# Border values through one ScalarE copy and three GpSimd copies, inverses turned earlier, two image products set apart, one filler more

## The chip, the cores and the metric

The program runs on all 8 NeuronCores of one Trainium2 chip. Each core does the whole network for one image of the batch; the cores do not talk to each other. The metric is device time in microseconds (us) of the slowest core. A profiled execution gives in addition the span of every core, from its first to its last instruction.

Engine names are those of the profile: PE is TensorE (PEld its weight loads), DVE is VectorE, ACT is ScalarE, POOL is GpSimd, SP is SyncE, which only issues DMAs here.

## The reference, cut to what matters

Input: `x` of shape (8, 16, 16, 192) in fp32. Four layers follow one another; each core sees one (16, 16, 192) image, 256 tokens.

```
def block(x):                                  # layers L0 and L3, different weights
    xn = layernorm(x) * g + b
    xw = pad 16x16 to 28x28 with zeros, cut into 4 windows of 14x14
    q, k, v = split(xw @ qkv_w + qkv_b)        # 12 heads of 16
    attn = q * 0.25 @ k.T + rel_h + rel_w      # 196 keys in each window
    out  = softmax(attn) @ v
    x1 = x + crop(out @ proj_w + proj_b)
    return x1 + gelu(layernorm(x1) @ w1 + b1) @ w2 + b2

def L1(x):  # gated bottleneck of 12 hidden channels
    xn = layernorm(x); h = xn @ W1 + b1
    return x + (h * sigmoid(1.702 * h)) @ W2 + b2

def L2(x):  # spectral mixing
    xf = rfft2(x); o1 = relu(complex block product of the kept modes, w1, b1)
    o2 = softshrink(complex block product(o1, w2, b2), 0.01)
    return irfft2(o2) + x

out = block_L3(L2(L1(block_L0(x))))
```

(The gate's exact form in L1 is shortened here; the kernel's line 1047 and 1056 have it.) Of the four windows only the first is full. The other three hold 28, 28 and 4 real tokens, and all their other keys and values are those of zero tokens, that is the biases.

## The kernel before, in words

The program is written engine by engine: one list of instructions for each of PE, ACT, DVE, POOL and SP, in program order, tied by semaphores. No scheduler reorders anything. An engine that waits for a semaphore holds up all that stands behind it in its own list.

**Attention** (functions of `attention_block`, called for L0 and for L3). Work goes in 16 units, two to a pair; `PAIRS` (line 49) lists the pairs. Units 0 to 7, 10, 11, 14 and 15 are heads in the full window ("full"), units 8, 9 and 12, 13 ("borders", "last_borders") hold the queries of the three border windows of all heads. For each unit: PE makes scores (`scores`, lines 541, 547, 558), DVE takes the negated row maximum (780), ACT the exponential with its sum (953, two ACTIVATE and two read-accumulator instructions), for border units DVE and POOL multiply by the inverse sum (785), PE transposes the probabilities (`transposes`, 578), ACT or DVE copies them to SBUF (`save_pt`, 376; ACT takes units 0, 2, 4, 6, 8, 10, 13, 14), and PE multiplies by the values (`outputs_full` 604, `outputs_border` 619, `outputs_corner` 633). The full window's inverse sums are spread out by POOL (`widen_pool`, 808), turned by PE (`turn_inverse`, 594), copied by ACT (`copy_inverse_act`, 823) and multiplied in by DVE (830, 838). The order of PE is written out by hand in `attention_pe` (649 to 685). Scores of a pair from the third on wait for the exponentials of two pairs before (line 536).

**Values.** `v_win[keys, n, head, ...]` has n = 0, 1 for the two halves of the full window and n = 2, 3, 4 for the border windows, n = 5 for bias rows alone. `fill_values_pool` (393) first fills n = 2 to 5 with the value bias; in L0 it waits for the DMA of `along` (`vectors_along_channels`). PE computes the border tokens' values into PSUM bank 5 (`border_values_pe`, 493), at partitions 0, 32 and 64. `border_values_act` (939 to 945) waits for the product and for the four fills, then copies three pieces of 28, 28 and 4 rows, each to partitions 0 and up of `v_win`; it stands in ACT's list after the exponentials of unit 3 and ahead of `save_pt` of unit 0 (lines 961 to 964). PE waits for all three copies (661) ahead of `outputs_full(pe, 0, 0)`, which writes bank 5.

**POOL's list in attention**: border keys, value fills (in L3 the fills stand much earlier), border queries (`border_queries_pool`, 434, three copies), `widen_pool` 0, four border multiplications, `widen_pool` 1 (`late_pool`, 812).

**L1 and L2** (functions `bottleneck` and `fourier`). PE makes the forward DFT of x (1123), the hidden product (1030), its DFT (1036) and its transposes (1040); `add_to_spectrum` (1064) adds the hidden part to the spectrum, two mixing layers follow (1098 to 1101) with ACT copies between, DVE shrinks (1168, 1171), PE transposes the spectrum in two channel halves (1144), DVE copies them (1174), and PE makes the inverse DFT (1151). `add_to_image` (1069) opens the two PSUM banks of the image (one per tile of 128 tokens) with the bottleneck's product. `keep_warm(n, bank)` (188) issues n matmuls of 128x128 on a tile of zeros, whose result nobody reads; they are called fillers below, and each leaves two records in the trace.

Of the kernel before, what the change touches and what calls it, by code (L numbers as in the profile page):

```python
# [111 lines left out]
def build(nc, a, out):  # L112
    with ExitStack() as ctx:
        def sb(name, shape):
            return ctx.enter_context(nc.sbuf_tensor(name, shape, F32))
# [30 lines left out]
        values, beside = v_parts[:, :, :, 0:4:3, :], v_parts[:, :, :, 1:3, :]  # L146
        neg_max = sb("neg_max", [128, RING, 2])
# [133 lines left out]
        def attention_block(L, first, stored):  # L281
# [367 lines left out]
            def attention_pe(pe):  # L649
# [11 lines left out]
                pe.wait_ge(border_v_saved, 3)  # L661
# [3 lines left out]
                scores(pe, 6)  # L665
                pair_transposes(pe, 4)
                outputs_full(pe, 0, 1)
                pe.wait_ge(q_ready, len(Q_ORDER))
                turn_inverse(pe, 0)
                scores(pe, 7)  # L670
                pair_transposes(pe, 5)
                outputs_border(pe, 0, 1)
# [139 lines left out]
            def late_pool(pool):  # L812
                border_queries_pool(pool)
                widen_pool(pool, 0)
                for u in BORDERS:
                    normalise_border(nc.gpsimd.tensor_scalar, pool, u, 1)
                widen_pool(pool, 1)
# [121 lines left out]
            def border_values_act(act):  # L939
                act.wait_ge(v_product, 2)  # L940
                act.wait_ge(values_filled, 4)
                for w in range(1, WINDOWS):
                    rows = slice(32 * (w - 1), 32 * (w - 1) + REAL[w])
                    nc.scalar.copy(values[0:REAL[w], w + 1],
                                          ps[rows, V_BANKS[1], 0:C].rearrange("k (a e d) -> k a e d", e=2, d=HD)).then_inc(border_v_saved, 1)
# [50 lines left out]
        def bottleneck():  # L996
# [22 lines left out]
            def pe_part(pe, spectrum_of_x, dft):  # L1019
# [21 lines left out]
                mm.then_inc(hid_turned, 1)  # L1041

# [32 lines left out]
        def fourier(x_ready, add_to_spectrum, add_to_image):  # L1075
# [50 lines left out]
            def pe_part(pe):  # L1126
# [11 lines left out]
                for c in range(2):  # L1138
                    if c == 1:
                        for t in range(TILES):  # L1140
                            add_to_image(pe, t, ps[:, Y_BANKS[t], 0:C])
                    pe.wait_ge(shr, c + 1)
                    for k in range(3):
                        mm = nc.tensor.transpose(ps[0:MH, T_BANKS[c], k * CH:(k + 1) * CH],
                                                 spec2[:, c, k * MH:(k + 1) * MH], start[0:CH, 0:CH])
                    mm.then_inc(tr, 1)
                keep_warm(2, IDLE_BANK)
# [251 lines left out]
```

## Time and profile before

| what | value |
|---|---|
| median of 3 runs | 121.95 us (121.74, 121.95, 123.12) |
| the profiled execution's own time | 122.99 us |
| its span on the slowest core (core 1) | 121.2 us |
| spans of the eight cores | 118.7 to 121.2 us |
| PE busy | 113.2 us, 93% of the span |
| ACT, DVE, POOL busy | 73.3 us (61%), 65.8 us (54%), 39.9 us (33%) |
| chain that ended last | PE 59%, ACT 12%, DVE 11%, SP's queue 8%, DMA 4% |

The page of the profile describes one core, the slowest. In its map of 40 slices each digit is the busy share of some 3 us; the line PEclk shows, in the same slices, which share of TensorE's full clock was granted. The chain is followed back from the last instruction, at each step to what released it. Timelines list instructions in order of time, with runs of the same kind merged; in square brackets is the idle time before and who ended it.

### The profile page before, as it was taken

What the parts mean: (1) busy time and instruction counts of PE and PEld (TensorE: products, weight loads), DVE (VectorE), ACT (ScalarE), POOL (GpSimd) and SP (SyncE); (2) the same over time, 40 slices, a digit from 0 to 9 for tenths busy, and PEclk for the clock granted to TensorE, in tenths of its full rate; (3) what the DMA queues carried; (4) which work ended last, traced back from release to release, by engine and by line L of the source; (5) the groups of instructions that cost most, each with busy time, mean ns of one, the idle gap of its engine ahead of it and who ended that gap; (6) DMA issues with size and microseconds to landing.
All of it is one profiled execution on the core that took longest, in us unless ns stands there. A gap on an engine that the chain in (4) does not pass through costs nothing.

```text
span 121.2 us, 3367 instructions; the slowest of 8 cores (118.7 to 121.2 us)
## 1 busy us (share of the span) xinstructions
PE 113.2 (93%) x1306; PEld 91.2 (75%) x1306; DVE 65.8 (54%) x181; ACT 73.3 (61%) x229; POOL 39.9 (33%) x107
## 2 busy tenths in 40 slices
PE   6989999699999999999899988999999999999991
PEld 6878896466687789867388787898767678778980
DVE  5844577759775930074203574336787977591011
ACT  4228797999795393434521017728999978547330
POOL 8899805016340195038400001580102552000000
PEclk9999999999999999999977999999999999999999
DMA  3518289600069911296000000000000000000001
GB/s 94 117 38 149 79 74 276 184 0 0 5 148 201 183 44 33 51 240 193 4 0 0 0 0 0 5 0 5 3 0 5 0 0 5 3 5 0 0 0 65
DMA packets 6685, 6.70 MB, mean 55 GB/s; under 512 B 711, under 2 KB 5964, under 8 KB 6670
## 3 DMA queue, kind: packets, MB, share of 16 engines
q1 hardware_dynamic: 6478, 6.37, 23.2%
q8 instruction: 10, 0.16, 0.6%
q10 hardware_dynamic: 192, 0.12, 0.5%
q14 instruction: 5, 0.04, 0.1%
HBM read 6.29 MB, written 0.20 MB: 54 GB/s over the span
## 4 chain that ended last, share of the span: by engine, by line
PE 59%; ACT 12%; DVE 11%; SPq 8%; DMA 4%; issue 3%; POOL 1%; ACTq 0%; POOLq 0%
PE ps L578 10%; PE ps L710 9%; SPq L196 8%; PE ps L703 6%; ACT probs L953 5%; DMA vectors_along_channels<-in_along 4%; PE ps L604 4%; PE ps L541 4%; PE ps L1098 2%; PE ps L558 2%; DVE L_ln_stats L222 2%; PE ps L619 2%; ACT xnT L265 2%; DVE x_n L248 2%; PE ps L258 2%
## 5 line engine op out<-in xcount | busy, mean ns | idle before, releaser
L953 ACT ACTIVATE probs<-ps,neg_max 112x196 f32<-112x196 f32 (+1 forms) x64 | 26.7, 455 | 0.8 <-DVE neg_max L780 0.8
L780 DVE TENSOR_REDUCE neg_max<-ps 112x2 f32<-112x392 f32 (+1 forms) x32 | 16.7, 559 | 5.1 <-PE ps L541 3.6
L578 PE MATMUL ps<-constants_and_vectors,probs 112*98 112x112 f32 (+1 forms) x128 | 16.6, 268 | 0.5 <-ACT probsT L376 0.4
L578 PEld LDWEIGHTS ps<-constants_and_vectors,probs 112*98 112x98 f32 (+1 forms) x128 | 12.2, 127 | 4.7 <-issue 3.1
L953 ACT ACTIVATION_READ_ACCUMULATOR probs<-ps,neg_max 112x1 f32 (+1 forms) x64 | 15.2, 237 | 0.0
L191 PE MATMUL ps<-idle_operand 128*128 128x128 f32 x86 | 13.1, 299 | 1.0 <-DVE idle_operand L1306 1.0
L191 PEld LDWEIGHTS ps<-idle_operand 128*128 128x128 f32 x86 | 12.1, 213 | 1.0 <-DVE idle_operand L1306 1.0
L201 ACT ACT_TABLE_LOAD x9 | 11.5, 1283 | 1.3 <-PEq L1390 1.2
L710 PE MATMUL ps<-xnT,L_w 96*128 96x256 f32 x48 | 11.9, 383 | 0.2
L541 PE MATMUL ps<-k_pair,q_pair 64*112 64x196 f32 x96 | 10.8, 345 | 0.0
L897 DVE TENSOR_TENSOR x_res<-x_res,ps 128x192 f32<-128x192 f32 x4 | 1.4, 354 | 17.0 <-PE ps L703 17.0
L376 DVE COPY probsT<-ps 98x448 f32<-98x448 f32 (+1 forms) x16 | 9.9, 632 | 0.9 <-PE ps L578 0.9
L975 ACT ACTIVATE hT<-ps,constants_and_vectors 128x256 f32<-128x256 f32 x12 | 5.7, 471 | 7.4 <-PE ps L710 7.4
L710 PEld LDWEIGHTS ps<-xnT,L_w 96*128 96x128 f32 x48 | 8.8, 189 | 1.4 <-ACT xnT L265 0.6
L376 ACT COPY probsT<-ps 98x448 f32<-98x448 f32 (+1 forms) x16 | 8.8, 560 | 1.4 <-PE ps L578 1.3
L229 ACT ACTIVATE L_ln_std<-L_ln_moments,epsilon 128x1 f32<-128x1 f32 x8 | 2.3, 294 | 12.1 <-DVE L_ln_moments L224 12.1
L541 PEld LDWEIGHTS ps<-k_pair,q_pair 64*112 64x112 f32 x96 | 7.6, 172 | 2.6 <-issue 1.5
L703 PE MATMUL ps<-L_w,hT 128*128 128x192 f32 x48 | 9.5, 330 | 0.0
L785 POOL TENSOR_SCALAR probs<-probs,border_inv 128x196 f32<-128x196 f32 x8 | 7.2, 903 | 6.3 <-DVE border_inv L790 6.0
L265 ACT ACTIVATE xnT<-ps,constants_and_vectors 96x128 f32<-96x128 f32 x10 | 4.5, 454 | 7.7 <-PE ps L258 7.7
L703 PEld LDWEIGHTS ps<-L_w,hT 128*128 128x128 f32 x48 | 8.2, 189 | 0.8 <-ACT hT L975 0.4
L388 POOL COPY k_pair<-constants_and_vectors 32x1176 f32<-32x1176 f32 (+1 forms) x8 | 7.3, 915 | 0.9 <-DVE x_n L248 0.5
(122 smaller groups left out, 194.5 us busy)
## 6 DMA issues: line engine op xcount, KB each, us to landing
L_w<-in_L_conv_mlp_w SPq DMA_DIRECT2D x4, 576.0 KB, 7.3
k_pair<-in_key_onehot SPq DMA_DIRECT2D x6, 98.0 KB, 3.9
L_w_qkv<-in_L_qkv SPq DMA_DIRECT2D x2, 192.0 KB
L_w_proj<-in_L_proj SPq DMA_DIRECT2D x2, 192.0 KB, 4.1
L_rel_pos<-in_L_rel_pos SPq DMA_DIRECT2D x15, 24.5 KB, 2.1
L_w_qkv<-in_L_qkv SPq DMA_DIRECT2D x2, 144.0 KB, 3.1
vectors_along_channels<-in_along SPq DMA_DIRECT2D x1, 288.0 KB, 4.8
dft<-in_dft SPq DMA_DIRECT2D x1, 288.0 KB
```

The costliest lines, as they stand in the source:

```text
L191: nc.tensor.matmul(ps[:, bank, 0:128], idle[:, :], idle[:, :], start=True, stop=True)
L196: queue.dma_start(dst, src).then_inc(done, 16)
L201: nc.scalar.activation(unused[:, n:n + 1], epsilon[:, 0:1], function)
L376: copy(probsT[:, u, 0:cols], PT[u][:, 0:cols]).then_inc(pt_saved[by_vector(u)], 1)
L388: nc.gpsimd.tensor_copy(k_pair[rows, slots, 1:WINDOWS, :].rearrange("c s w k -> c s (w k)"), k_bias[rows, 0:n].rearrange("c (s o) -> c s o ...
L541: mm = nc.tensor.matmul(S[bank][0:QHALF, t, :], q_pair[rows, par, slot, QHALF * t:QHALF * t + QHALF], k_pair[rows, slot, 0, :], start=True ...
L578: mm = nc.tensor.transpose(PT[u][:, at:at + q], probs[0:q, u % RING, t, HALF * k:HALF * k + HALF], start[0:q, 0:q])
L703: return nc.tensor.matmul(ps[:, Y_BANKS[t], 0:C], hT[:, f, 128 * t:128 * t + 128], w2[:, f, :], start=f == 0, stop=f == FT - 1)
L710: mm = nc.tensor.matmul(ps[:, H_BANKS[f % 3], 0:TOK], w1[:, k, 128 * f:128 * f + 128], xnT[0:CH, k, :], start=k == 0, stop=k == 1)
L780: nc.vector.tensor_reduce(neg_max[0:rows, u % RING, :], S[s_bank(u)][0:rows, :, :], AXX, ALU.max, negate=True).then_inc(max_done, 1)
L785: op(probs[:, u % RING, t, :], probs[:, u % RING, t, :], border_inv[:, u % RING, t:t + 1], None, ALU.mult).then_inc(border_ready[t], 1)
L953: ex = nc.scalar.activation(probs[0:rows, u % RING, t, :], S[s_bank(u)][0:rows, t, :], ACT.Exp, bias=neg_max[0:rows, u % RING, t:t + 1], a ...
```

## The change

Five edits:

1. ACT copies rows 0 to 67 of the border value product to a new SBUF tile `border_v` in one instruction and no longer waits for the value fills. POOL places the three pieces from there into `v_win`, behind the border queries. `border_v_saved` is 1 after ACT's copy and 4 after POOL's last.
2. PE waits for 1 instead of 3 ahead of `outputs_full(pe, 0, 0)`, and for 4 ahead of `outputs_border(pe, 0, 1)`.
3. `turn_inverse(pe, 0)` stands ahead of the transposes of pair 4 (the border units 8 and 9) instead of behind `outputs_full(pe, 0, 1)`.
4. In L1, one filler into bank 1 is added behind the transposes of the hidden tile.
5. In L2, `add_to_image` of tile 1 moves behind the second half's spectrum transposes, in place of two fillers there.

```
+        border_v = sb("border_values_by_window", [68, C])
...
-                pe.wait_ge(border_v_saved, 3)
+                pe.wait_ge(border_v_saved, 1)
                 outputs_full(pe, 0, 0)
                 scores(pe, 5)
                 pair_transposes(pe, 3)
                 scores(pe, 6)
+                pe.wait_ge(q_ready, len(Q_ORDER))
+                turn_inverse(pe, 0)
                 pair_transposes(pe, 4)
                 outputs_full(pe, 0, 1)
-                pe.wait_ge(q_ready, len(Q_ORDER))
-                turn_inverse(pe, 0)
                 scores(pe, 7)
                 pair_transposes(pe, 5)
+                pe.wait_ge(border_v_saved, 4)
                 outputs_border(pe, 0, 1)
...
             def late_pool(pool):
                 border_queries_pool(pool)
+                border_values_pool(pool)
+                pool.wait_ge(border_v_saved, 4)
                 widen_pool(pool, 0)
...
             def border_values_act(act):
                 act.wait_ge(v_product, 2)
-                act.wait_ge(values_filled, 4)
+                nc.scalar.copy(border_v[:, :], ps[0:68, V_BANKS[1], 0:C]).then_inc(border_v_saved, 1)
+
+            def border_values_pool(pool):
+                pool.wait_ge(values_filled, 4)
+                pool.wait_ge(cols_ready, 3)
                 for w in range(1, WINDOWS):
-                    rows = slice(32 * (w - 1), 32 * (w - 1) + REAL[w])
-                    nc.scalar.copy(values[0:REAL[w], w + 1],
-                                          ps[rows, V_BANKS[1], 0:C].rearrange("k (a e d) -> k a e d", e=2, d=HD)).then_inc(border_v_saved, 1)
+                    p = 32 * (w - 1)
+                    pool.wait_ge(border_v_saved, w)
+                    nc.gpsimd.tensor_copy(values[0:REAL[w], w + 1],
+                                          border_v[p:p + REAL[w], :].rearrange("k (a e d) -> k a e d", e=2, d=HD)
+                                          ).then_inc(border_v_saved, 1)
...
                 mm.then_inc(hid_turned, 1)
+                keep_warm(1, 1)
...
                     if c == 1:
-                        for t in range(TILES):
-                            add_to_image(pe, t, ps[:, Y_BANKS[t], 0:C])
+                        add_to_image(pe, 0, ps[:, Y_BANKS[0], 0:C])
...
                     mm.then_inc(tr, 1)
-                keep_warm(2, IDLE_BANK)
+                add_to_image(pe, 1, ps[:, Y_BANKS[1], 0:C])
                 pe.wait_ge(sT, 2)
```

## Rows read from the trace of the kernel before

**Rows 1.** The page, core 1: busy time by engine, and the granted clock in 40 slices.

```profile
PE 113.2 (93%) x1306; PEld 91.2 (75%) x1306; DVE 65.8 (54%) x181; ACT 73.3 (61%) x229; POOL 39.9 (33%) x107
...
PEclk9999999999999999999977999999999999999999
```

**Rows 2.** Spans and granted clock of the cores.

```profile
core 0: 121.1 us, clock 0.986
core 1: 121.2 us, clock 0.986
...
core 3: 119.4 us, clock 1.000
```

**Rows 3.** Timeline of PE, core 1, L0: start, duration, what, idle before.

```profile
20.17 0.97 PE L578 MATMUL ps<-constants_and_vectors,probs 112*98 112x112 f32 x8
...
22.42 0.94 PE L578 MATMUL ps<-constants_and_vectors,probs 112*98 112x112 f32 x8 [0.43 <-ACT probsT L376]
24.06 0.57 PE L558 MATMUL ps<-k_pair,q_cols 64*32 64x196 f32 x16 [0.69 <-ACT probs L953]
```

**Rows 4.** Timeline of ACT, core 1, L0.

```profile
20.74 0.98 ACT L944 COPY v_win<-ps 28x192 f32<-28x192 f32 x3 [0.78 <-POOL v_win L397]
21.74 0.53 ACT L376 COPY probsT<-ps 98x448 f32<-98x448 f32 x1
```

**Rows 5.** Timeline of POOL, core 1, L0.

```profile
19.45 1.20 POOL L397 COPY v_win<-vectors_along_channels 98x192 f32<-98x192 f32 x4 [4.12 <-DMA vectors_along_channels<-in_along]
...
20.87 0.34 POOL L441 COPY q_corner<-q_pair 128x12 f32<-128x12 f32 x2
```

**Rows 6.** Timeline of PE, core 0, L0.

```profile
20.96 0.97 PE L578 MATMUL ps<-constants_and_vectors,probs 112*98 112x112 f32 x8
...
23.91 0.57 PE L558 MATMUL ps<-k_pair,q_cols 64*32 64x196 f32 x16 [0.23 <-ACT probs L953]
```

**Rows 7.** Timeline of ACT, core 1, L3: saves of units 0 and 10.

```profile
87.89 0.53 ACT L376 COPY probsT<-ps 98x448 f32<-98x448 f32 x1
...
99.14 0.53 ACT L376 COPY probsT<-ps 98x448 f32<-98x448 f32 x1 [0.65 <-PE ps L578]
```

**Rows 8.** Timeline of PE, core 1, L3.

```profile
87.26 0.97 PE L578 MATMUL ps<-constants_and_vectors,probs 112*98 112x112 f32 x8
...
90.20 0.57 PE L558 MATMUL ps<-k_pair,q_cols 64*32 64x196 f32 x16 [0.21 <-ACT probs L953]
...
95.31 1.28 PE L578 MATMUL ps<-constants_and_vectors,probs 128*98 128x128 f32 x8
...
97.32 0.41 PE L594 MATMUL ps<-constants_and_vectors,inverse_by_head_columns 112*128 112x112 f32 x2
...
98.51 0.97 PE L578 MATMUL ps<-constants_and_vectors,probs 112*98 112x112 f32 x8
```

**Rows 9.** Timeline of POOL, core 1, L3: border units 8 and 9.

```profile
93.66 1.80 POOL L785 TENSOR_SCALAR probs<-probs,border_inv 128x196 f32<-128x196 f32 x2
```

**Rows 10.** Timeline of PE, core 1, L1 and L2.

```profile
59.36 1.18 PE L1064 MATMUL ps<-L_hid_spectrum,L_weights 13*96 13x288 f32 x4 [0.31 <-DVE L_hid_spectrum L1058]
...
66.91 0.91 PE L1069 MATMUL ps<-L_weights,L_hid_T 13*128 13x192 f32 x4
67.76 0.45 PE L1144 MATMUL ps<-constants_and_vectors,mixed 96*96 96x96 f32 x3
...
68.75 2.22 PE L1151 MATMUL ps<-spectrum_T,idft 96*128 96x192 f32 x12
```

**Rows 11.** Timeline of DVE, core 1, L2.

```profile
67.00 0.45 DVE L1171 TENSOR_TENSOR mixed<-ps,clipped 96x288 f32<-96x288 f32 x1
...
68.25 0.45 DVE L1174 COPY spectrum_T<-ps 96x288 f32<-96x288 f32 x1 [0.42 <-PE ps L1144]
```

**Rows 12.** Stretches of cores 1 and 3: length, busy times, granted clock, DMA.

```profile
61.71:66.31 4.60, 4.60 (x20) 3.77 (x19) 0.74 (x2) 0.81 (x2) 0.00 (x0) 0.63 0.00 0
...
61.52:64.45 2.93, 2.93 (x21) 2.45 (x20) 0.74 (x2) 0.81 (x2) 0.00 (x0) 1.00 0.00 0
```

## The prediction

> **What bounds the kernel now.** I read the page first. TensorE is busy 93% of the span, and no other engine reaches two thirds [rows 1]; the chain of waits gives PE 59% of its length. So an edit pays only where it closes an idle moment of PE, or where it makes PE itself faster. The clock line shows the one place where PE is slow: two slices of forty at 0.7 [rows 1], the 21st and 22nd, that is 60.6 to 66.7 us, in L2. The spans of the cores come next [rows 2]. Core 1 (121.2 us) and core 0 (121.1) are slowest, both with a mean clock of 0.986; core 3 takes 119.4 at 1.000, and the other five are no slower than it. The stretches explain the difference [rows 12]: the two mixing layers take 4.60 us on core 1 at a mean granted clock of 0.63, and 2.93 us on core 3 at 1.00. With the two levels 0.50 (1.2 GHz) and 1.00 (2.4 GHz) a mean of 0.63 is some 3.4 of the 4.60 us at the low one. The fall costs 1.67 us. Cores 0 and 1 have it, the other six do not, with the same program.
>
> Then the timelines of attention, for the waits that the change touches. In L0 of core 1 ACT waits 0.78 us for the value fills, which POOL could not start before the DMA of the biases landed at 19.4 [rows 4, 5]. PE then waits 0.43 for ACT's save of unit 0 and 0.69 for the exponentials of unit 5 [rows 3]. On core 0, where that DMA came early, PE starts the same scores after 0.23 us of idling [rows 6], and in L3 of core 1 after 0.21 [rows 8].
>
> **Against which time.** The profiled execution took 122.99 us for a span of 121.2, so 1.8 lie around the span. Without the fall of the clock its slowest cores would be at 121.1 - 1.67 = 119.4 (core 0), 119.5 (core 1) and 119.4 (core 3), 121.2 us in all. The three runs are 121.74, 121.95 and 123.12: the third looks like the profiled one, the other two lie 0.5 to 0.75 above what I work out without a fall. I sum in the profiled execution and carry that remainder openly.
>
> **Border values, ACT's side.** Three copies in 0.98 us become one of 68 rows. One third of that row is 0.33; a copy's time here hardly depends on its rows, so I take 0.33 and ACT is free 0.65 us earlier in each block, and 0.78 more on core 1 in L0. But what stands next in ACT's list is the save of unit 0, which needs PE's transposes. How long that takes is seen where ACT demonstrably waits: transposes start at 98.51, the save at 99.14, that is 0.63 later [rows 7, 8]. In L3 the first transposes start at 87.26; adding 0.63 gives 87.89, which is where the save starts today [rows 7, 8]. The three copies end just as the transposes do. So in L3 the gain is 0 (bounds: nothing, and at best PE's idling before the scores at 90.20, 0.21 and with the modelled tail of the matmul before it some 0.3, an estimate). In L0 of core 1 transposes start at 20.17 [rows 3], the save could start at 20.80 and starts at 21.74 [rows 4]: 0.94 us. Then PE's order is as in L3, where the scores follow the first transposes by 90.20 - 87.26 = 2.94: 20.17 + 2.94 = 23.11 instead of 24.06, **0.95 us on core 1**. On core 0 the same distance is already 23.91 - 20.96 = 2.95 [rows 6]: **0** there, and so on every core on which the biases come in time.
>
> **Border values, POOL's side.** POOL places three pieces behind the border queries. Nearest rows: 0.30 for one of the four fills, 0.17 for a small corner copy [rows 5]; I take 0.3 and a handover each, 1.1 us. In L0 of core 1 the queries end at 21.21, so the values lie ready at about 22.3. Queued behind them on POOL is the spreading of the inverses, which waits for the exponentials of unit 7, and those come after the scores of pair 4 have begun in either version (23.11 at the earliest in L0). The first reader of the values, `outputs_border(0, 1)`, stands in PE's list behind even the transposes of pair 5, which start at 98.51 in L3 [rows 8], 11 us after the first transposes. Cost 0; without that cover it would be the 1.1 us. `outputs_full(0, 0)` now waits for ACT's copy alone, which is over before the save of unit 0.
>
> **Inverses ahead of the border transposes.** PE does the same two transposes, 0.34 us from start to next start [rows 8], at another place. POOL spreads the inverses ahead of the row at 93.66 [rows 9], the border transposes start at 95.31 [rows 8], so no wait is added. Nor is one removed: POOL's second border multiplication ends at 95.46 [rows 9], and unit 9's transposes are the second half of the row at 95.31, from 95.95 on [rows 8]. The saves of units 8 and 9 come up to 0.34 later against PE; ACT idles 0.65 some 3 us behind them [rows 7], which takes that up. 0 (bounds: a gain of 0.05, and a loss of the 0.34 per block if that slack is used otherwise).
>
> **Image products apart.** Both products take 0.85 us, from 66.91 to 67.76 [rows 10]. The second spectrum transposes stand behind them, while their operand is done at 67.00 + 0.45 = 67.45 [rows 11]. A handover from DVE to PE takes 0.05 (68.25 + 0.45 = 68.70, PE starts at 68.75 [rows 10, 11]). With one product PE is free at 67.33, so the transposes start at 67.50 instead of 67.76, and all behind them moves by **0.26 us, on every core**. The other product (0.42) then fills 67.9 to 68.35 and the inverse DFT starts at 68.49. It replaces two fillers of 0.44. Bounds: 0, if the product delays the inverse DFT after all, and 0.26.
>
> **The filler.** PE idles 0.31 us before 59.36 [rows 10], until DVE has copied the hidden spectrum. One filler of 0.22 fits in; it delays nothing. Its effect can only be on the clock, and the trace cannot price that: cores 0 and 1 fell soon after, core 3 with the same gap did not. Bounds: 0 and the whole 1.67 us on cores 0 and 1. I take the whole, since the stretch behind that gap was undecided between cores, and PE will be busier in it than on any of the eight.
> The Trainium skill, "TensorE: Matmul & The Clock Gate", in "What's actually happening", says that half clock is the default and that recent activity of the array releases it. By that rule the filler works for the full clock, and taking two fillers out of L2 works against it; the trace agrees as far as only the stretch with gaps and small products fell.
>
> **Sum.** Core 0: 121.1 - 1.67 - 0.26 = 119.2. Core 3: 119.4 - 0.26 = 119.1. Core 1: 121.2 - 0.95 - 1.67 - 0.26 = 118.3. Slowest 119.2, plus 1.8: 121.0 us for an execution like the profiled one. From the median instead: 121.95 - 0.26 = 121.7 if the unexplained 0.5 to 0.75 stays, less if it was a late bias DMA as on core 1. I take the middle, **121.3 us**, own range 120.5 to 121.8.
>
> **Rivals.** *ACT's time is PE's time.* If ACT can use its 0.65 us after all, PE's 0.3 of idling goes in each block: 121.3 - 0.6 = 120.7. For it: in L0 and L3 alike PE waits for ACT there [rows 3, 8]. Against it: the sum 87.26 + 0.63. 17%.
> *The filler does not hold the clock.* Core 0 still falls: 121.1 - 0.26 + 1.8 = 122.65 us in such executions. For it: one added filler against a fall that began only two microseconds behind the gap, with PE working; the fall shows in one of three runs and in the profiled one, so it reaches the median only if it becomes common. 18%.
> *The clock falls in a new place (slower).* PE now idles from 67.33 to 67.50, two fillers of L2 are gone, and soon after comes L3's layer norm, where PE idles again. If PE drops to 1.2 GHz there, the price is like that of the fall seen, 1.67 us, on any core: 121.3 + 1.67 = 123.0, and 124.3 if the old fall stays too. It decides as soon as one of eight cores has it in most executions. Against it: fillers around L3's norm remain, and the granted clock was 1.00 there on all cores. 10%.
> My forecast has the rest, 55%.
>
> **How the numbers follow.** A measurement of this kernel tells about 1% from no change: under 120.73 is faster, over 123.17 slower. Of the forecast I put 15 points under 120.73 (the late DMA was in the median, and its remainder goes too) and 40 within; the first rival's 17 count as faster, the second's 18 as within 1%, the third's as 7 slower and 3 within. Faster 0.32, same 0.61, slower 0.07. The range goes from 120.3, below the first rival, to 122.8, above the second; it leaves out most of the third rival and the low tail.
>
> **What would show it.** In the trace after: the distance from the first transposes to the third pair's scores is 2.94 us in both blocks on every core; ACT idles about 0.65 before the save of unit 0 in L3 (a save starting under 0.6 after the transposes would prove the first rival); POOL's three copies end near 22.3; inverse transposes before 95.3 without idling; spectrum transposes 0.26 earlier against the shrink, with a PE gap under 0.2; a granted clock of 1.00 on all cores from 55 to 70 us. The prediction is wrong if the clock still falls near 62 us, if it falls elsewhere, or if the slowest span without a fall is not near 119.

## The result, and the profile after

The changed kernel takes **120.37 us** (median of seven runs, 120.21 to 127.93), the kernel before 121.95 on the same chip (median of seven, 121.19 to 123.12). The ratio is 0.987, with an interval of 0.982 to 0.991. Medians in this document take in all executions, while ratios leave out the slow ones (over 1.5% above the fastest of the same kernel, or with one die over 1% longer than the other at a lower clock), such as the 127.93, in which one core shows a mean clock of 0.855 and three others 0.951. The forecast was 121.3, in a range of 120.3 to 122.8; the time lies at its lower edge and under the forecast's own range of 120.5 to 121.8. The change is 1.58 us, where 0.65 was forecast.

The page of the kernel after, its slowest core, with the lines that answer to [rows 1]:

```profile
PE 111.5 (94%) x1304; PEld 90.4 (76%) x1304; DVE 65.4 (55%) x181; ACT 72.0 (61%) x225; POOL 41.9 (35%) x113
...
PEclk9999999999999999999999999999999999999999
```

PE's busy time fell by 1.7 us and the slices at 0.7 are gone. Spans and granted clock of the cores:

```profile
core 0: 118.3 us, clock 1.000
core 1: 118.0 us, clock 1.000
core 2: 118.6 us, clock 0.999
...
core 7: 118.6 us, clock 1.000
```

No core runs at 0.986 as cores 0 and 1 did in [rows 2]. 120.37 less the span of 118.6 leaves 1.8 around it, as before.

Where the time went is read by cutting each core's span at points that both kernels pass on PE, and taking the distances from start to start (us):

| Stretch on PE | before | after |
|---|---|---|
| L0: first transposes to the scores of pair 4 | 2.95; core 1: 3.89 | 2.93 to 2.95 |
| L0 and L3, each: those scores to the corner outputs | 12.04 to 12.05 | 11.71 to 11.73 |
| L1: mixing layers to the first spectrum transposes | 4.17; cores 0 and 1: 5.85 | 4.17 to 4.18 |
| L2: first spectrum transposes to the inverse DFT | 2.19 to 2.23 | 1.97 to 1.98 |
| L3: relative positions to the first transposes | 10.13 to 10.15; cores 0, 1: 10.45, 10.41 | 10.14 to 10.26 |
| L3: first transposes to the scores of pair 4 | 2.94 to 2.96 | 2.94 to 2.95 |
| L3: corner outputs to the projection | cores 0, 1: 2.06; others 2.23 to 2.33 | 2.30 to 2.32 |

Every other stretch between these is equal to within 0.02, except that core 6 before waited 0.23 longer ahead of L0's first transposes (10.37 against 10.14), and that the start of attention scatters between cores in both (10.03 to 10.94). For core 0 the sum of the differences, in the order of the table and with the start of its attention 0.17 earlier, is -0.01 - 0.66 - 1.68 - 0.21 - 0.31 - 0.02 + 0.26 - 0.17 = -2.8 us: from 121.1 to 118.3. Three terms are those of the prediction: the clock, the image product, the border values (core 1 alone). One is not: **0.33 us in each attention block, on all eight cores**, where the prediction had 0.

**Border values.** Timeline of ACT after, core 2, L3 (start, duration, what, idle before):

```profile
84.38 0.32 ACT L945 COPY border_values_by_window<-ps 68x192 f32<-68x192 f32 x1
85.35 0.53 ACT L377 COPY probsT<-ps 98x448 f32<-98x448 f32 x1 [0.65 <-PE ps L579]
```

Timeline of PE after, core 2, L3 (the last three rows belong to the next paragraph):

```profile
84.72 0.97 PE L579 MATMUL ps<-constants_and_vectors,probs 112*98 112x112 f32 x8
...
87.67 0.57 PE L559 MATMUL ps<-k_pair,q_cols 64*32 64x196 f32 x16 [0.21 <-ACT probs L963]
...
92.77 0.41 PE L595 MATMUL ps<-constants_and_vectors,inverse_by_head_columns 112*128 112x112 f32 x2
93.02 1.04 PE L579 MATMUL ps<-constants_and_vectors,probs 128*98 128x128 f32 x8
93.99 0.87 PE L605 MATMUL ps<-probsT,v_win 98*32 98x196 f32 x16
```

ACT's copy takes 0.32 (0.33 forecast) and ACT then idles the 0.65 it saved. The save of unit 0 starts 85.35 - 84.72 = 0.63 behind the transposes, the distance the prediction took from [rows 7, 8], and PE waits the same 0.21 before the scores. In L0 core 0 of this execution got its biases at 19.54, about when core 1 did in [rows 5]; that is 1.25 ahead of this core's first transposes (20.79), against 0.72 there, so the wait that is avoided here is smaller. POOL on that core, and under it PE:

```profile
19.54 1.21 POOL L398 COPY v_win<-vectors_along_channels 98x192 f32<-98x192 f32 x4 [3.51 <-DMA vectors_along_channels<-in_along]
...
21.43 1.12 POOL L953 COPY v_win<-border_values_by_window 28x192 f32<-28x192 f32 x3
26.58 0.52 POOL L810 COPY inverse_by_head_columns<-inv 112x128 f32<-112x128 f32 x2 [4.03 <-DVE inv L798]
```

```profile
23.73 0.57 PE L559 MATMUL ps<-k_pair,q_cols 64*32 64x196 f32 x16 [0.21 <-ACT probs L963]
```

POOL places the three pieces in 1.12 us, from 21.43 to 22.55 (forecast: 1.1 us, ready at 22.3), and then idles 4 us, so its side costs nothing. PE waits 0.21, not the 0.69 of [rows 3].

**Inverses.** In the PE rows above the border transposes now take 93.99 - 93.02 = 0.97 from start to next start; in [rows 8] they took 96.52 - 95.31 = 1.21, and the inverse transposes behind them another 0.34 (now 0.25). Together 1.22 instead of 1.55. The weight loads show why, before (core 1, L3), and under it after (core 2):

```profile
95.31 0.39 PEld L578 LDWEIGHTS ps<-constants_and_vectors,probs 128*98 128x98 f32 x4 [0.33 <-issue]
95.94 0.39 PEld L578 LDWEIGHTS ps<-constants_and_vectors,probs 128*98 128x98 f32 x4 [0.24 <-issue]
...
97.32 0.20 PEld L594 LDWEIGHTS ps<-constants_and_vectors,inverse_by_head_columns 112*128 112x128 f32 x2 [0.31 <-issue]
```

```profile
92.77 0.20 PEld L595 LDWEIGHTS ps<-constants_and_vectors,inverse_by_head_columns 112*128 112x128 f32 x2 [0.33 <-issue]
92.93 0.88 PEld L579 LDWEIGHTS ps<-constants_and_vectors,probs 128*98 128x98 f32 x8
```

Before, the eight loads come as two groups of four with a hole of 0.24 us between them; after, all eight come in one piece. The hole is a wait of PE that its own row hides, since eight transposes with a hole stand there as one row of 1.28 us. The transposes of unit 9 write the PSUM bank that DVE's save of unit 7 empties (line 572 waits for it). That save, before (core 1) and after (core 2):

```profile
95.22 0.61 DVE L376 COPY probsT<-ps 98x448 f32<-98x448 f32 x1
```

```profile
92.68 0.61 DVE L377 COPY probsT<-ps 98x448 f32<-98x448 f32 x1
```

Before it ends at 95.83, 0.5 behind the start of the transposes, and the second group starts at 95.94. After, the transposes start at 93.02 and the save ends at 93.29, while unit 8's four transposes still run: the inverse transposes have filled the wait. Besides, the loads idle 0.31 to 0.33 where these transposes follow a product (at 95.31 and 97.32 before, at 92.77 after). This is no fixed price: ahead of the last inverse transposes of the same block (102.86) no idling is listed. Where the inverses stand directly ahead of the border transposes there is one such change less: the loads at 92.93 follow without idling, 0.09 ahead of their own transposes, whereas behind a product the loads and the first transpose start together (95.31 both times).
The Trainium skill, "Perfetto Trace Analysis", in "Tensor Engine Instruction (MATMUL, LD_WEIGHTS)", says that the end of a PE instruction is estimated by the profiler and not observed. The trace agrees: the row of 1.28 us shows no idling, and the weight loads of the same 1.21 us do.

**Image product.** Timeline of PE after, core 2, L1 and L2, and under it DVE:

```profile
58.54 0.39 PE L192 MATMUL ps<-idle_operand 128*128 128x128 f32 x2
59.01 1.18 PE L1075 MATMUL ps<-L_hid_spectrum,L_weights 13*96 13x288 f32 x4
...
64.89 0.59 PE L1080 MATMUL ps<-L_weights,L_hid_T 13*128 13x192 f32 x2
65.48 0.45 PE L1154 MATMUL ps<-constants_and_vectors,mixed 96*96 96x96 f32 x3
65.87 0.59 PE L1080 MATMUL ps<-L_weights,L_hid_T 13*128 13x192 f32 x2
66.48 2.22 PE L1161 MATMUL ps<-spectrum_T,idft 96*128 96x192 f32 x12
```

```profile
64.97 0.45 DVE L1181 TENSOR_TENSOR mixed<-ps,clipped 96x288 f32<-96x288 f32 x1
```

The shrink ends at 65.42 and the second spectrum transposes start at 65.48. They are 65.48 - 64.97 = 0.51 behind its start; in [rows 10, 11] it was 67.76 - 67.00 = 0.76. The gain is 0.25. The added filler, the two records at 58.54, closes most of the gap of 0.31 ahead of the hidden products. The stretch behind it, core 2 (length, busy times of PE, PEld, DVE, ACT, POOL, granted clock, DMA):

```profile
57.80:64.10 6.30, 6.07 (x34) 4.15 (x33) 1.33 (x4) 2.27 (x6) 0.69 (x2) 1.00 0.00 0
```

It has the full clock here and on the other seven.

### The profile page after: what moved, and what is told of

Read it like the earlier page. It is cut to its first block, busy times and chain, and to the rows that moved or that the text cites. A ratio compares the mean times of both kernels' runs of the same rounds, so it can differ in the third digit from the quotient of the medians.

```text
span 118.6 us, 3367 instructions; the slowest of 8 cores (117.7 to 118.6 us)
## 1 busy us (share of the span) xinstructions
PE 111.5 (94%) x1304; PEld 90.4 (76%) x1304; DVE 65.4 (55%) x181; ACT 72.0 (61%) x225; POOL 41.9 (35%) x113
## 4 chain that ended last, share of the span: by engine, by line
PE 72%; DVE 10%; ACT 8%; SPq 4%; issue 3%; DMA 2%; ACTq 0%
PE ps L579 10%; PE ps L712 9%; PE ps L542 7%; PE ps L513 6%; PE ps L705 6%; PE ps L605 4%; SPq L197 4%; PE ps L476 3%; ACT probs L963 3%; PE ps L486 2%; PE ps L559 2%; DMA L_rel_pos<-in_L_rel_pos 2%; DVE L_ln_stats L223 2%; PE ps L620 2%; ACT xnT L266 2%
## 5 line engine op out<-in xcount | busy, mean ns | idle before, releaser
L579 PE MATMUL ps<-constants_and_vectors,probs 112*98 112x112 f32 (+1 forms) x128 | 16.1, 267 | 0.0
L192 PE MATMUL ps<-idle_operand 128*128 128x128 f32 x84 | 13.7, 313 | 1.0 <-DVE idle_operand L1316 1.0
L192 PEld LDWEIGHTS ps<-idle_operand 128*128 128x128 f32 x84 | 12.6, 227 | 1.1 <-DVE idle_operand L1316 1.0
```

Source lines behind the costliest of these rows:

```text
L192: nc.tensor.matmul(ps[:, bank, 0:128], idle[:, :], idle[:, :], start=True, stop=True)
L579: mm = nc.tensor.transpose(PT[u][:, at:at + q], probs[0:q, u % RING, t, HALF * k:HALF * k + HALF], start[0:q, 0:q])
```

## The experiments

Four questions: why the inverse move pays, whether the filler holds the clock, what the late biases cost, and whether ACT's time is worth something elsewhere. Times are medians; the ratio is to the kernel before, measured beside it, with its interval. "A fall" is an execution in which some core shows a mean clock of 0.986 or less; in the mixing layers of the kernel before it cost 1.68 us. That mean alone does not say where in the span the clock fell. The kernel after and the runs below were not all measured at the same time or on the same chip, so differences of 0.2 or less between their medians say little.

**The inverses back behind the border transposes** (all else as after).

```diff
                 scores(pe, 6)
-                pe.wait_ge(q_ready, len(Q_ORDER))
-                turn_inverse(pe, 0)
                 pair_transposes(pe, 4)
                 outputs_full(pe, 0, 1)
+                pe.wait_ge(q_ready, len(Q_ORDER))
+                turn_inverse(pe, 0)
                 scores(pe, 7)
```

> The changed kernel with the inverse's transposes of quad 0 back behind outputs_full(0, 1). Theory A: in the kernel before, PE stood still inside the transposes of pair 4, since unit 9's transposes need the PSUM bank that VectorE's save of unit 7 was still reading (that save ends at 95.83, PE goes on at 95.94); the move lets the inverse's 0.34 us run in that hole, so undoing it costs 0.31 to 0.33 us in each block, 0.65 in all: about 121.0 us, and the distance from the scores of pair 4 to the corner outputs goes from 11.72 back to 12.05 us in both blocks. Theory B (as I predicted: no wait there, the gain between the mixing layers and the end is chance of DMA timing): no difference, 120.4, distance 11.7.

Measured: 120.89 us, ratio 0.990 [0.987, 0.994]. Pair 4's scores to the corner outputs take 12.04 to 12.06 in both blocks on every core. PE, core 2, L3:

```profile
93.70 1.28 PE L579 MATMUL ps<-constants_and_vectors,probs 128*98 128x128 f32 x8
94.92 0.87 PE L605 MATMUL ps<-probsT,v_win 98*32 98x196 f32 x16
95.72 0.41 PE L595 MATMUL ps<-constants_and_vectors,inverse_by_head_columns 112*128 112x112 f32 x2
96.06 0.92 PE L542 MATMUL ps<-k_pair,q_pair 64*112 64x196 f32 x8
```

The 1.28 is back. So the 0.33 per block belongs to the move alone, not to ACT's copy or to POOL's new work. The median is worse by 0.52, the stretches say 0.66. Four of the eight cores here also lack a loss of 0.25 us that all eight have after (last section), which could be the difference.

**DVE's save of unit 7 ahead of the maximum of unit 11** (in the kernel before, inverses not moved).

```diff
+                    if pair == 5:
+                        save_pt(nc.vector.tensor_copy, dve, 2 * pair - 3)
                     maxima_dve(dve, 2 * pair + 1)
-                    save_pt(nc.vector.tensor_copy, dve, 2 * pair - 3)
+                    if pair != 5:
+                        save_pt(nc.vector.tensor_copy, dve, 2 * pair - 3)
```

> The kernel before with VectorE's save of unit 7 ahead of its maximum of unit 11; nothing else changes. It tells apart what held unit 9's transposes (95.94 in the trace before). Theory A (the bank of unit 7's probabilities, freed by that save): the save ends near 94.74 + 0.61 = 95.35 instead of 95.83, unit 9's transposes follow unit 8's without a hole, and the distance from the scores of pair 4 to the corner outputs falls from 12.05 to about 11.7 us in both blocks, as in the changed kernel, without moving the inverse. The exponential of unit 11 comes 0.5 later, which ScalarE's idling before unit 10's save takes up. About 0.65 us faster than before. Theory B (GpSimd's border multiplication of unit 9 held them): the hole stays, 12.05 us.

Measured: 122.25 us, ratio 0.998 [0.992, 1.004]. Five of ten executions have a fall; the median of the others is 121.31, that of the kernel before beside it, also without falls, 121.57. The weight loads on core 2, L3:

```profile
93.63 0.83 PEld L578 LDWEIGHTS ps<-constants_and_vectors,probs 128*98 128x98 f32 x8 [0.33 <-issue]
94.64 0.49 PEld L604 LDWEIGHTS ps<-probsT,v_win 98*32 98x32 f32 x16 [0.18 <-issue]
```

One group of eight: with the bank empty in time the hole is gone, and the transposes take 94.64 - 93.63 = 1.01 instead of 1.21. The hole was therefore a wait for DVE and not for POOL's multiplication of the border probabilities, which this edit doesn't touch. But the whole distance falls only to 11.95 to 11.98, by 0.08: the maximum of unit 11 comes later, its exponentials by 0.29, and 0.12 is given back between two later groups of transposes, which start 99.02 - 97.94 = 1.08 apart instead of 100.78 - 99.82 = 0.96. The wait was real, and 0.12 of the 0.20 came back later; that the later exponentials are why is argued and not shown.

**The inverses between the scores of pair 7 and the transposes of pair 5** (else as after): the border transposes have their wait again, but the inverses still stand ahead of transposes.

```diff
-                pe.wait_ge(q_ready, len(Q_ORDER))
-                turn_inverse(pe, 0)
                 pair_transposes(pe, 4)
                 outputs_full(pe, 0, 1)
                 scores(pe, 7)
+                pe.wait_ge(q_ready, len(Q_ORDER))
+                turn_inverse(pe, 0)
                 pair_transposes(pe, 5)
```

> The changed kernel with the inverse's transposes between the scores of pair 7 and the transposes of pair 5, so still beside other transposes, but not in the hole that VectorE's save of unit 7 leaves. It splits the 0.33 us per block of the move. Theory A (two parts: 0.20 from filling the hole, 0.13 from one changeover less, since TensorE loads no weights ahead when the shape of its products changes): the distance from the scores of pair 4 to the corner outputs is 12.05 - 0.13 = 11.92. Theory B (the hole alone is the gain): 12.05. Theory C (standing beside other transposes is the whole gain): 11.72.

Measured, one run: 120.47 us. The distance is 11.86. PE, core 1, L3:

```profile
92.78 1.29 PE L579 MATMUL ps<-constants_and_vectors,probs 128*98 128x128 f32 x8
...
95.66 0.41 PE L595 MATMUL ps<-constants_and_vectors,inverse_by_head_columns 112*128 112x112 f32 x2
95.91 0.93 PE L579 MATMUL ps<-constants_and_vectors,probs 112*98 112x112 f32 x8
96.77 0.46 PE L620 MATMUL ps<-probsT,v_win 98*32 98x28 f32 x32
```

The hole is back (1.29), yet 12.05 - 11.86 = 0.19 stays gained. The inverses and the transposes behind them take 96.77 - 95.66 = 1.11, where apart they took 0.34 and 0.90: one change of product fewer is worth 0.13 there. So the 0.33 has two parts, about 0.19 from the order (0.13 of it seen in these rows) and, as the rest, 0.14 from the wait that the inverses cover. The split rests on one profiled execution, in which all eight cores agree (11.85 to 11.87).

**The filler.** Left out of the kernel after, and put into the kernel before, by one line behind the transposes of the hidden layer:

```diff
                 mm.then_inc(hid_turned, 1)
-                keep_warm(1, 1)
```

> The changed kernel without the added filler. Theory A: the filler is what holds the clock in the mixing layers; without it some cores fall to 0.50 near 62 us in about half of the executions, those executions take 1.2 to 1.7 us longer than 120.4, and several of the runs list a core at a mean clock near 0.986. Theory B: the clock holds for another reason (all work arrives 0.3 to 0.6 us earlier, or chance of the day); then all executions stay at 120.4 and no core is under 0.995.

Measured: 120.72 us, ratio 0.990 [0.983, 0.996]; two of six executions have a fall (121.92 and 121.93; the others 120.18 to 120.72). Of the 17 executions of the two runs beside it that keep the filler (the inverses back, the image products together again) none has one.

> The kernel before with the added filler alone. Theory A: no execution shows a fall near 62 us; the scatter of the kernel before (121.2 to 123.1) shrinks to 121.2 to 121.9, median 121.4, all cores at a mean clock of 0.997 or more. Theory B: the scatter stays, with several executions over 122.5 and cores at 0.986.

Measured: 121.63 us, ratio 0.996 [0.993, 0.999]; one of twelve executions has a fall (123.04), where the kernel before, run beside it, had 10 of 21. Over all its executions beside these experiments the kernel before had a fall in 30 of 61, with medians of 122.94 with one and 121.76 without (a disturbed execution of 131.90 counts among the 30, as one of its cores shows 0.986); all kernels here that lack the filler (that one among them) had 41 of 81, all that have it, the kernel after included and its disturbed execution left out, 4 of 70. The single filler moves the odds, and only that: it doesn't exclude the fall.

Where the clock fell is known only in profiled executions. Without the filler it is the mixing layers each time: cores 0 and 1 before, and core 6 of the kernel before with late biases (below), all with 5.85 instead of 4.17 in that stretch. With the filler one fall has a trace, and it lies elsewhere. It is on core 6 of the first of the two tries on the order of products (below), in L0, behind a wait of PE for a DMA:

```profile
11.04 3.13 PE L476 MATMUL ps<-L_rel_pos,qT 128*32 128x112 f32 x64 [1.11 <-DMA L_rel_pos<-in_L_rel_pos]
```

On core 2 the same products take 1.74. The granted clock of core 6 is 0.52 from 11.04 to 14.11, and 1.00 in its mixing layers, which take 4.17. The change doesn't touch that place.

**The image products together again, with two fillers** (else as after).

```diff
-                        add_to_image(pe, 0, ps[:, Y_BANKS[0], 0:C])
+                        for t in range(TILES):
+                            add_to_image(pe, t, ps[:, Y_BANKS[t], 0:C])
...
-                add_to_image(pe, 1, ps[:, Y_BANKS[1], 0:C])
+                keep_warm(2, IDLE_BANK)
```

> The changed kernel with both image products ahead of the second spectrum transposes again and the two fillers behind them again. Theory A: 0.25 us slower (120.6), the distance from the first spectrum transposes to the inverse DFT 2.22 instead of 1.97 us. Rival: the two fillers are worth something for the clock, then some of this comes back; if the granted clock stays 1.00 on all cores in both, that rival has nothing here.

Measured: 120.59 us, ratio 0.987 [0.982, 0.991]. First spectrum transposes to inverse DFT: 2.22 to 2.23 on every core, 0.25 more than after; the median is 0.22 more. None of seven executions has a fall, as after.

**ACT's three copies and their wait back** (else as after).

```diff
-                nc.scalar.copy(border_v[:, :], ps[0:68, V_BANKS[1], 0:C]).then_inc(border_v_saved, 1)
+                act.wait_ge(values_filled, 4)
+                for w in range(1, WINDOWS):
+                    ...
```

PE again waits for 3 ahead of `outputs_full(pe, 0, 0)`, and POOL's three copies are gone.

> The changed kernel with ScalarE's three copies and its wait for the value fills back. Theory A: where the biases land in time nothing changes (first transposes to scores of pair 4: 2.95 us); a core on which they land late loses up to 1.2 us in L0, so the slowest core's time scatters more: median 120.7, several executions over 121, against 120.4. Theory B (ScalarE's 0.65 us per block are on the path): 1.2 us slower in every execution and on every core, 121.6, with the distance over 3.3 us in both blocks.

Measured: 120.61 us, ratio 0.987 [0.984, 0.991]; one of twelve executions has a fall. In L3 the first transposes stand 2.93 to 2.97 ahead of pair 4's scores, as after. In L0 it is 2.94 to 2.97 on six cores, and 3.22 and 4.10 on the two whose biases came late. So ACT's 0.65 us is worth nothing, and freedom from the wait is worth 0.28 and 1.16 on those cores.

**The biases' DMA issued later**, behind the projection's and the first MLP matrix, in the kernel before and in the kernel after alike.

```diff
-                sp.dma_start(along[:, 0:1, :], ...).then_inc(along_loaded[0], 16)
                 load(A0, "proj")
-                load(A0, "mlp")
+                issue(sp, A0["mlp"][0][:1], A0["mlp"][1])
+                sp.dma_start(along[:, 0:1, :], ...).then_inc(along_loaded[0], 16)
+                issue(sp, A0["mlp"][0][1:], A0["mlp"][1])
...
```

> The kernel before with the DMA of the first bias vector issued behind that of L0's first MLP matrix instead of ahead of the projection's, so that it lands 1 to 3 us later on every core. Theory A: ScalarE's border copies wait for the value fills, unit 0's save starts 0.98 us behind the fills' end, and the distance from the first transposes to the scores of pair 4 in L0 grows from 2.95 by 1 to 2.5 us on most cores: 123 to 124.5 us. Rival: PE or ScalarE finds other work and it costs under 0.5.

Measured: 124.25 us, ratio 1.016 [1.008, 1.023]. The distance in L0 is 2.95 to 5.28. Its core 3, ACT and then PE:

```profile
22.91 0.98 ACT L944 COPY v_win<-ps 28x192 f32<-28x192 f32 x3 [2.17 <-POOL v_win L397]
```

```profile
24.59 0.95 PE L578 MATMUL ps<-constants_and_vectors,probs 112*98 112x112 f32 x8 [1.82 <-ACT probsT L376]
26.22 0.57 PE L558 MATMUL ps<-k_pair,q_cols 64*32 64x196 f32 x16 [0.68 <-ACT probs L953]
```

PE loses 5.28 - 2.95 = 2.33 us there. All four executions also had a fall, as 30 of 61 do without the delay, so part of the 124.25 is the clock.

> The changed kernel with the same late bias DMA. Theory A: ScalarE no longer waits for the fills; only GpSimd does, and PE feels it only where the border queries, which stand behind the fills, come later than the scores of pair 4, some 2.7 us later than the point at which the kernel before begins to lose: 120.4 to 121.0, distance 2.95 on most cores. Rival: the wait has only changed its place, and it loses as much as the kernel before does.

Measured: 120.48 us, ratio 0.987 [0.980, 0.993], and 2.93 to 2.94 on seven cores, 3.03 on one. POOL, core 6, the slowest:

```profile
20.18 1.21 POOL L398 COPY v_win<-vectors_along_channels 98x192 f32<-98x192 f32 x4 [4.74 <-DMA vectors_along_channels<-in_along]
...
22.07 1.12 POOL L953 COPY v_win<-border_values_by_window 28x192 f32<-28x192 f32 x3
```

On core 0 POOL's fills start only at 21.39, 1.17 behind the first transposes (20.22), and PE loses 0.09. On core 3 of the kernel before they start at 21.62, 0.68 behind the first transposes, and PE loses 2.33. With the biases that late the kernel after loses at most 0.1.

**The order of the first products**, two tries on the kernel after. One puts the scores of pair 2 and the first transposes ahead of the product of the border values:

```diff
-                border_values_pe(pe)
                 scores(pe, 2)
                 pair_transposes(pe, 0)
+                border_values_pe(pe)
                 scores(pe, 3)
...
-                    if u == 3:
-                        border_values_act(act)
...
+                    if u == 4:
+                        border_values_act(act)
```

> A version that goes on from the changed kernel: in both blocks PE does the scores of pair 2 and the transposes of units 0 and 1 ahead of the border value product, and ScalarE copies that product behind the exponentials of unit 4 instead of ahead of unit 0's save. Theory A: ScalarE's 0.65 us of idling before unit 0's save goes, the exponentials of unit 5 end early enough, and PE's wait before the scores of pair 4 (0.21 idle) is gone: first transposes to these scores 0.2 to 0.3 us shorter, after allowing for the 0.78 us product now between them, in each block; 119.8 to 120.0 us. Rival: the next wait (unit 2's transposes for unit 0's save, or the maxima) takes its place, 120.4.

Measured: 121.17 us, ratio 0.992 [0.989, 0.996], slower than the kernel after; two of twelve executions have a fall. PE, core 2, L0:

```profile
19.76 0.92 PE L542 MATMUL ps<-k_pair,q_pair 64*112 64x196 f32 x8 [0.58 <-ACT probs L963]
```

The product of the border values had covered the time in which the scores of pair 2 wait for their queries (line 530 waits until DVE has made them). Without it PE idles 0.58. Of this 0.21 comes back, since PE no longer idles ahead of pair 4's scores: from the relative positions to those scores it takes 13.44 to 13.46 on most cores in both blocks, 0.37 more than the 13.08 after. The row names ACT; the wait in the program is for DVE's work on the queries, the last of which before these scores runs from 19.22 to some 19.7.

The other puts the transposes first, then the scores of pair 2, then that product, and ACT's border copy behind the exponentials of unit 5:

```diff
-                border_values_pe(pe)
-                scores(pe, 2)
                 pair_transposes(pe, 0)
+                scores(pe, 2)
+                border_values_pe(pe)
                 scores(pe, 3)
...
-                    if u == 3:
+                    if u == 5:
                         border_values_act(act)
```

> Goes on from the changed kernel, after the version with scores of pair 2 first had made PE wait 0.58 us for VectorE's queries: now the transposes of units 0 and 1 come first, then the scores of pair 2, then the border value product; ScalarE copies that product behind the exponentials of unit 5. Theory A: the queries are ready when the scores want them, ScalarE saves unit 0 right behind the exponentials of unit 3, and PE's wait before the scores of pair 4 goes: the distance from the relative products to those scores is 13.08 - 0.28 = 12.80 us in each block, the median 119.8. Rival: VectorE's maxima of pair 2 come too late and the exponentials of unit 5 end where they did, 13.08 and 120.4.

Measured: **119.91 us** (119.84 to 120.61, six runs), ratio 0.983 [0.979, 0.988]. It is faster than the kernel before, measured beside it. The kernel after was not; five of the six executions lie under its lowest (120.21), but the two ratios' intervals overlap. ACT and then PE, core 3, L3:

```profile
84.13 0.57 ACT L377 COPY probsT<-ps 98x448 f32<-98x448 f32 x1
85.20 0.42 ACT L963 ACTIVATE probs<-ps,neg_max 112x196 f32<-112x196 f32 x1 [0.49 <-DVE neg_max L782]
```

```profile
82.77 0.93 PE L579 MATMUL ps<-constants_and_vectors,probs 112*98 112x112 f32 x8
...
87.08 0.57 PE L559 MATMUL ps<-k_pair,q_cols 64*32 64x196 f32 x16
```

ACT's save no longer waits for PE, the work that is there covers the queries too, and PE starts pair 4's scores without idling. From the relative positions to those scores it takes 12.73 or 12.74 in L0 on seven cores (12.73 to 12.86 in L3) instead of 13.08 (13.08 to 13.20 in L3), a gain of 0.34; behind them 11.86 to 11.90 instead of 11.72, 0.17 given back per block. That leaves some 0.34 over both blocks, where the medians differ by 0.46.

## Why the prediction was right, and where it was wrong

- **Where the kernel is bound: right.** Every gain found is a stretch of PE that got shorter; ACT's 0.65 us by itself was worth nothing.
- **Border values, ACT's side: right in both halves.** 0 in L3 and on cores with early biases, because the save waits for PE's transposes (0.63 both times); the rival "ACT's time is PE's time" falls with the run that put the copies back. Where the biases are late the forecast was 0.95 on one core. That core's stretch is 3.89 before and 2.93 after, but this pair doesn't test it, because in the execution after its biases were early (POOL's fills start at 15.99). The delayed DMA does test it: 2.33 lost on a core before, at most 0.1 after. (The 2.94 that the prediction gives for "the third pair's scores" is the distance to those of pair 4.)
- **POOL's side: right**, 1.12 us behind a cover of 4.
- **The inverse move: wrong.** The step said "Nor is one removed" and costed the move at 0, with 0.05 as the best bound. It removed 0.33 per block, 0.66 in all. The step looked for a wait only at the multiplication by POOL. It did note that unit 9's transposes start at 95.95, but took the 1.28 us of the row in [rows 8] for work, though eight transposes of 112 rows take 0.97 in the same timeline. The wait for DVE's save of unit 7, and the price of one change of product more, stood in the weight loads, which the prediction didn't read.
- **The image product: right**, 0.25 for 0.26 (0.21 on core 0).
- **The filler: right in direction, by a bound and not by a mechanism.** The fall (1.67 forecast, 1.68 measured) was taken as gone, and with the filler it is gone in 66 of 70 executions. It was argued from one trace with two fallen cores of eight; the runs showed that half of the executions fall and half do not, and why they differ stays open. So the median of the kernel before holds the fall only in part: the 122.94 and 121.76 lie on its two sides. The rival of a fall that stays isn't borne out as the common case. The rival of a fall in a new place named L3's layer norm, and no trace shows one there; but the one fall with the filler that has a trace is in a place that the prediction didn't consider, L0, and the other three of the 70 have none. That two fillers fewer in L2 work against the clock was not seen: no fall in six executions after, and none in seven with two fillers back.
- **The remainder of 0.5 to 0.75 us: the choice was half wrong.** The text left open whether it was a late bias DMA and took the middle. Without a fall the kernel before takes 121.76; less 0.66 and 0.25 that is 120.85, and the kernel after has 120.37. Late biases account for most of the 0.48 between. The kernel before with the filler and the kernel after with its inverses back were measured side by side, and differ only in the border values and the image product: 121.54 (without its fall) against 120.89, that is 0.65, of which 0.25 are the image product and 0.40 remain for the border values. In the profiled execution of the former two cores have the late biases, with 3.31 and 4.14 in the stretch that otherwise takes 2.95. The run with the three copies back gives 0.24 (120.61 against 120.37, not measured side by side). That late biases are the whole 0.48 is not shown.
- **The sum.** Core 0 was to be 119.2 and is 118.3. The difference is -0.66 (inverses), -0.31 (more time ahead of L3's first transposes before, 10.45 against 10.14, not in the sum; the two fallen cores have it, but it isn't a price of the fall, as five cores at full clock have it in the run with DVE's save moved and six in the kernel before with late biases; its cause stays open), -0.17 (start) and +0.26 (below): -0.9. Had the inverse move been costed right, the forecast would have been 121.3 - 0.66 = 120.6.
- **That the time lies in the stated range is in part luck.** The range reached down to 120.3 only to take in the rival "ACT's time is PE's time", which the runs exclude; the forecast's own range, from 120.5, was missed by 0.13. The change came out 2.4 times as large as forecast (1.58 for 0.65), mostly for want of the 0.66 of the inverses.

## What to carry to other kernels

A row of several transposes or products that is longer than its neighbours of the same kind may hold a wait: read the weight loads of the same stretch, form by form, before a move on the bound engine is costed at nothing. Small work of that engine that has no early deadline belongs ahead of an operation that waits for a buffer, beside products of its own kind. A wait on a DMA that reaches the bound engine through two others may not show in the profiled execution and still be in the median, so look at the same stretch on every core.

## What the runs showed that was not expected

- With the same program the clock of TensorE falls in half of the executions (30 of 61), as a rule to a mean of 0.986 over the span on a core, 1.68 us each where the mixing layers of a fallen core were traced. Of all executions without the added filler 41 of 81 had a fall; with it, 0.22 us in a gap of 0.31 us, two microseconds ahead, 4 of 70.
- Where the border or inverse transposes follow a product the weight loads often idle 0.31 to 0.33 us, though not in every place, and one change more costs PE 0.13 to 0.19.
- In L3, and not in L0, PE loses 0.25 us among the 32 small products of line 620. After, core 2, in L0 and in L3:

```profile
36.69 0.46 PE L620 MATMUL ps<-probsT,v_win 98*32 98x28 f32 x32
...
100.33 0.71 PE L620 MATMUL ps<-probsT,v_win 98*32 98x28 f32 x32
```

In the kernel before six of eight cores have it, the two fallen ones not; after, all eight; with the inverses back four. It takes back some of what the move gives in L3. Its cause stays open, as does that of the 0.17 which the last order gives back.
